# Interleaving the first sequence of an audio tower with the folding of its weights

## The chip, the cores and the metric

The kernel runs on one core of one Trainium2 chip. The metric is the device time of an execution in microseconds, as the median of several runs. A profiled execution of the kernel gives the trace from which the rows below are taken. Its engines are TensorE (PE, with its weight loads as PEld), VectorE (DVE), ScalarE (ACT), GpSimd (POOL) and SyncE (SP), which here only issues transfers.

## The reference

64 sequences of 16384 samples pass through three layers, all in float32: patches become tokens, tokens attend to each other and to eight memory rows, and a mixture of eight experts follows. Cut to what matters:

```python
patches = x[:, :, arange(255)[:, None] * 64 + arange(128)]      # 255 windows of 128 samples per sequence
h = patches @ W1.T @ W2.T + b2                                   # D = 192

n = layernorm(h)
cat = concat([n, memory])                                        # 255 + 8 rows
q, k, v = cat @ Wq + bq, cat @ Wk + bk, cat @ Wv + bv
h = h + (softmax(q @ k.T * D ** -0.5) @ v)[:255] @ Wo + bo

x = layernorm(h)                                                 # 16 groups of 4 sequences
gate, idx = top_k(softmax(x @ w_router), 2)
h = h + sum(gate * relu(x @ wi[e]) @ wo[e])                      # at most C tokens per expert and group
```

## The kernel before

**Three stages.** An opening folds the weights. An attention stage then runs 76 iterations, a pipeline over the 64 sequences in which an iteration t works on the tokens of sequence t, the queries and values of t-1, the softmax of t-2 and the output of t-3, and, from t = 7 on, on the routing of whole groups. Last, an expert stage runs 92 blocks of 384 tokens (`experts`). Each engine has its own instruction stream, written out by hand; they meet only at semaphores, so the order in which an engine's program lists its work is the order in which it does it.

**The opening.** Instead of multiplying each patch by W1, W2 and then Wq, Wk, Wv, the kernel multiplies the weights among each other once ("folds"). In TensorE's order: W2 and Wo are transposed (L678); W1 and W2 are multiplied into `h_w` (L682); the router and b2 are averaged (L685); the centred product `w21c` is transposed (L688); router and Wo are combined (L692); Wq, Wk and Wv are multiplied with `gT` (L696 to L700); three small products with 8 columns follow (L702 to L704); and then, behind a wait for VectorE's `vm_rep` (set_dve 9), the folds into ps_p, ps_s and ps_o (L708 to L713). The helper `fold` records all of them as L671. From ps_p come `q_w` and the last two columns of `h_w`, from ps_s the rows `row_r` and `row_c`, from ps_o `v_w` and `vm_full`. ScalarE and VectorE copy these out (L379 to L389, L514 to L518); `row_*` and `vm_full` are then split into a high and a low part (`row_hi`, `row_lo`, `vm_hi`, `vm_lo`), and VectorE combines the parts into `small_w` (L538 to L542) and `vmem` (L543 to L545). The counter of VectorE's steps, set_dve, has then reached SET_DVE = 17. TensorE, ScalarE and GpSimd all wait for that value before iteration 0 (L723, L390, L342).

**Transfers.** SP issues the weights in the order W2, Wo, Wq, Wk, Wv, W1, all counted by one semaphore, weights_in, and then ten small vectors, all counted by vectors_in: router, b2, four biases, two parts of memory, and the broadcasts of b2 and bo. TensorE waits for all six weights before its first transposes (L667) and for all ten vectors before the averaging (L684). The patches of sequences 0 to 2 follow in the queue. In its iterations SP loads sequence t+3; in iteration 1, behind the load of sequence 4, which waits for pt_ready 1 (L272), it issues the slot table's fill, four fills of zeros and eight junk lists (L288 to L298).

**A sequence's first steps.** TensorE transposes the patches (`patches_in`, L719), ScalarE copies them (`patches_out`, L395), TensorE multiplies them by `h_w` (L732), VectorE adds `h_bias` (L557) and takes mean and variance (L561, L574, L580), GpSimd raises the variance to -1/2 (`rr`, L355), ScalarE scales the patches by it (L432), and VectorE places five small products of `rr` and the tokens into `xyp` (L618 to L644). In the next iteration TensorE transposes `pt` and `xyp` (L741, L751) and multiplies by `small_w`, `q_w` and `v_w` (L778 to L784); ScalarE copies v (L438); then come the scores (L806, L807).

## Time and profile before

| | us |
|---|---|
| median of three runs | 1549.26 |
| the three runs | 1547.3, 1549.26, 1549.73 |
| the profiled execution | 1546.81 |
| its span | 1545.1 |
| TensorE busy | 1454.5 (94% of the span) |
| VectorE busy | 1103.2 (71%) |
| ScalarE busy | 964.2 (62%) |
| GpSimd busy | 1136.9 (74%) |

The span runs from the first to the last instruction that the profiler recorded. The shares are averages over three stages with different limits, so they don't say what holds the opening; for that one reads the instructions in order of time and what ended each idle stretch. In such a row, several instructions of one line and form are merged: "x4" means four of them, the first number is the start of the first, the second the time that they cover together. The text in square brackets tells how long the engine had been idle and what released it. A row of a stretch has its bounds and length, then the busy time and (x count) of PE, PEld, DVE, ACT and POOL, TensorE's granted clock (1.00 is full speed), the DMA engines' busy share and GB/s.

### The profile page before, as it was taken

How to read it: one execution, taken by the hardware profiler on the slowest of the kernel's cores; microseconds unless marked ns; L12 is line 12 of the kernel's file. 1: busy time of each engine (PE TensorE's matmuls, PEld its weight loads, DVE VectorE, ACT ScalarE, POOL GpSimd, SP SyncE). 2: the span in 40 equal slices, each digit the busy share in tenths (PEclk: the TensorE clock that was granted, in tenths of full speed). 3: DMA queues.
4: the chain of work that ended last, by engine and by line, in shares of the span. 5: the costliest groups of instructions: out<-in, count | busy, mean ns of one | idle time of the engine just before them, and what ended most of it. 6: DMA issues, size and time to landing. Idle time of an engine off the chain costs nothing.

```text
span 1545.1 us, 30889 instructions
## 1 busy us (share of the span) xinstructions
PE 1454.5 (94%) x9278; PEld 1409.9 (91%) x9278; DVE 1103.2 (71%) x3112; ACT 964.2 (62%) x2133; POOL 1136.9 (74%) x907
## 2 busy tenths in 40 slices
PE   5899999899991699999999999999999999999996
PEld 4799889799981699999999999999999999999996
DVE  3589999788887466666667676767676767676764
ACT  1578888678871356565656565656566666666663
POOL 2127777677776488878878888878888878887885
PEclk8899999999995799999999999999999999999999
DMA  1356777344533244444444454544444444445453
GB/s 41 117 144 127 151 143 131 79 93 92 97 77 67 70 106 93 106 93 106 93 106 93 106 95 105 95 105 95 105 93 106 95 103 96 105 94 105 94 105 49
DMA packets 171976, 153.64 MB, mean 99 GB/s; under 512 B 56499, under 2 KB 148530, under 8 KB 171811
## 3 DMA queue, kind: packets, MB, share of 16 engines
q0 software_dynamic: 60160, 63.58, 25.9%
q1 hardware_dynamic: 111394, 88.06, 22.0%
q8 instruction: 76, 1.25, 0.4%
q14 instruction: 90, 0.73, 0.3%
q10 hardware_dynamic: 256, 0.02, 0.0%
HBM read 56.90 MB, written 58.49 MB: 75 GB/s over the span
## 4 chain that ended last, share of the span: by engine, by line
PE 66%; issue 0%; DMA 0%; POOL 0%; SPq 0%; DVE 0%; ACT 0%; POOLq 0%
PE ps_hid L1424 31%; PE ps_y L1435 21%; PE ps_y L1437 9%; PE ps_xT L1409 4%; POOL out L1323 0%; DMA xrow<-normalized_tokens,tab 0%; DMA tab<-slot_table 0%; SPq L1292 0%; SPq L1289 0%; DVE xmain_lo L1367 0%; SPq L1297 0%; ACT xmain_hi L1332 0%; DVE xrest_lo L1368 0%; SPq L1287 0%; DVE yrow L1396 0%
## 5 line engine op out<-in xcount | busy, mean ns | idle before, releaser
L1323 POOL DMA_INDIRECT out<-yrow,tab x276 | 438.2, 1588 | 125.1 <-issue 107.1
L1435 PE MATMUL ps_y<-wout,hid_hi 128*128 128x384 f32 x1656 | 483.4, 362 | 0.0
L1311 POOL DMA_INDIRECT xrow<-normalized_tokens,tab x276 | 384.6, 1393 | 96.6 <-issue 72.0
L1388 DVE SCALAR_TENSOR_TENSOR hid_lo<-ps_hid,hid_hi 128x384 fp32r<-128x384 f32 x552 | 307.9, 558 | 198.1 <-ACT hid_hi L1353 198.1
L1437 PE MATMUL ps_y<-wout,hid_lo 128*128 128x192 f32 x1656 | 414.6, 250 | 0.0
L1353 ACT ACTIVATE hid_hi<-ps_hid 128x384 fp32r<-128x384 f32 x552 | 271.7, 492 | 222.2 <-PE ps_hid L1424 222.2
L1437 PEld LDWEIGHTS ps_y<-wout,hid_lo 128*128 128x128 f32 x1656 | 316.4, 191 | 0.0
L1435 PEld LDWEIGHTS ps_y<-wout,hid_hi 128*128 128x128 f32 x1656 | 311.0, 188 | 0.0
L1036 POOL DMA_INDIRECT slot_table<-entry,idx x224 | 224.2, 1001 | 68.1 <-issue 65.6
L1361 ACT ACTIVATE yrow<-ps_y,tab 128x192 f32<-128x192 f32 x276 | 116.5, 422 | 160.3 <-PE ps_y L1437 159.0
L1424 PE MATMUL ps_hid<-xmain_hi,wmain_hi 128*128 128x384 f32 x552 | 187.9, 340 | 2.1 <-DVE xrest_lo L1368 2.1
L1424 PE MATMUL ps_hid<-xrest_lo,wrest 128*128 128x384 f32 x552 | 186.5, 338 | 0.0
L1424 PE MATMUL ps_hid<-xmain_lo,wmain_hi 128*128 128x384 f32 x552 | 185.7, 336 | 0.0
L1424 PE MATMUL ps_hid<-xrest_hi,wrest 128*128 128x384 f32 x552 | 185.4, 336 | 0.0
L1424 PE MATMUL ps_hid<-xmain_hi,wmain_lo 128*128 128x384 f32 x552 | 185.2, 336 | 0.0
L1396 DVE SCALAR_TENSOR_TENSOR yrow<-ps_y,tab,yrow 128x192 f32<-128x192 f32 x276 | 106.4, 413 | 72.9 <-ACT yrow L1361 72.9
L355 POOL TENSOR_TENSOR rr<-vare,half 128x4 f32<-128x4 f32 x68 | 70.6, 1038 | 106.2 <-DVE vare L580 104.7
L1379 DVE TENSOR_TENSOR wout<-wo_all,wout 128x1152 fp32r<-128x1152 f32 x92 | 125.0, 1359 | 0.4 <-issue 0.3
L1373 DVE TENSOR_TENSOR wmain_lo<-wi_main_all,wmain_hi 128x768 fp32r<-128x768 f32 x92 | 88.2, 958 | 51.2 <-ACT wmain_hi L1338 51.2
L1343 ACT ACTIVATE wout<-wo_all 128x1152 fp32r x92 | 107.4, 1167 | 0.0
L1424 PEld LDWEIGHTS ps_hid<-xmain_hi,wmain_hi 128*128 128x128 f32 x552 | 104.1, 189 | 2.6 <-issue 2.5
L1424 PEld LDWEIGHTS ps_hid<-xmain_lo,wmain_hi 128*128 128x128 f32 x552 | 104.4, 189 | 0.0
(285 smaller groups left out, 2674.0 us busy)
## 6 DMA issues: line engine op xcount, KB each, us to landing
wrest<-wi_rest_all SPq DMA_DIRECT2D x92, 384.0 KB, 3.0
out<-h SPq DMA_DIRECT2D x64, 192.0 KB, 4.7
normalized_tokens<-xn SPq DMA_DIRECT2D x64, 192.0 KB
p<-in_x SPq DMA_DIRECT2D x127, 64.0 KB
wo_all<-in_L_ffn_wo SPq DMA_DIRECT2D x8, 576.0 KB
xrow<-normalized_tokens,tab POOLq DMA_INDIRECT x276, 3.3
out<-yrow,tab POOLq DMA_INDIRECT x276
normalized_tokens<-xn SPq DMA_DIRECT2D x64, 64.0 KB
```

The source lines that it names most:

```text
L1036: pool.indirect_dma_start(self.tab_dram, bass.IndirectOffsetOnAxis(ap=self.idx[:, g % 2, i:i + 1], axis=0), self.entry[:, g % 2, i // TPG, ...
L1311: pool.indirect_dma_start(xrow[:, b % 3, j, :], None, xs_dram, bass.IndirectOffsetOnAxis(ap=tab[:, b % 4, j, 0:1].bitcast(I32), axis=0), b ...
L1323: pool.indirect_dma_start(out, bass.IndirectOffsetOnAxis(ap=tab[:, b % 4, j, 0:1].bitcast(I32), axis=0), yrow[:, b % 2, j, :], None, bound ...
L1343: act.activation(wout[:, b % 2, :, 0, :], w.wo[:, bass.ds(at, FT * D)].rearrange("p (f d) -> p f d", f=FT), ACT.Copy).then_inc(wo_hi, 1)
L1353: act.activation(hid[0][:, f, :], ps_h[:, f % 3, 0:TB], ACT.Relu).then_inc(h_hi, 1)
L1361: act.activation(yrow[:, b % 2, j, :], ps_y[:, j, 0:D], ACT.Copy, scale=tab[:, b % 4, j, 1:2]).then_inc(y_half, 1)
L1379: dve.tensor_tensor(wout[:, b % 2, :, 1, :], w.wo[:, bass.ds(at, FT * D)].rearrange("p (f d) -> p f d", f=FT), wout[:, b % 2, :, 0, :].bit ...
L1388: dve.scalar_tensor_tensor(hid[1][:, f, :], ps_h[:, f % 3, 0:TB], 0.0, hid[0][:, f, :].bitcast(F32), ALU.max, ALU.subtract).then_inc(h_lo, 1)
L1396: ins = dve.scalar_tensor_tensor(yrow[:, b % 2, j, :], ps_y[:, j, D:2 * D], tab[:, b % 4, j, 1:2], yrow[:, b % 2, j, :], ALU.mult, ALU.add)
L1424: ins = pe.matmul(ps_h[:, f % 3, 0:TB], ww, xx[:], start=(n == 0), stop=(n == len(terms) - 1))
L1435: pe.matmul(ps_y[:, j, 0:2 * D], slots_f[0], wout[:, b % 2, f, :, :].rearrange("p h d -> p (h d)"), start=(f == 0), stop=False)
L1437: ins = pe.matmul(ps_y[:, j, D:2 * D], slots_f[1], wout[:, b % 2, f, 0, :], start=False, stop=(f == FT - 1))
```

## The change

The opening is put in another order; what is computed stays the same.

- Transfers: W2 and W1 go first, then router and b2, then Wo, then Wq, Wk, Wv, then the other small vectors. W1, W2, Wo and the router's two transfers get semaphores of their own, so that each consumer waits for its own inputs. TensorE waits for all other weights and vectors before the products with Wq, Wk and Wv.
- TensorE transposes the first sequence's patches before the fold into ps_p, and multiplies them by `h_w` between the two pairs of folds into ps_s. The fold into ps_p and each pair get their own step of set_pe.
- ScalarE copies the columns of `h_w` and of `h_bias` first, and scales sequence 0's patches before it splits `vm_full`.
- VectorE sets its masks and constants while it waits, then adds, takes the statistics and the variance of sequence 0, and only then copies `row_c`, `v_w` and `vm_full`. The small products of sequence 0 come ahead of `row_lo_r` and `small_w`; `vm_lo` and `vmem` come last.
- The waits for SET_DVE before iteration 0 are gone on ScalarE and GpSimd. TensorE waits for `small_w` (SET_SMALL) before its first use and for `vmem` (SET_DVE) in iteration 3.

The constants follow: NWEIGHTS is 3, NVECTORS 8, SET_SMALL 19, SET_DVE 22. The hunks left out declare the four new semaphores and replace the steps of iteration t in the loops by calls of the new functions under the condition 0 < t < B.

```diff
@@ -251,14 +256,15 @@
...
     def _(sp):
-        sp.dma_start(w2_sb[:], rows(W2)).then_inc(weights_in, 16)
-        sp.dma_start(wo_x[:, :, 0:D], rows(Wo)).then_inc(weights_in, 16)
+        sp.dma_start(w2_sb[:], rows(W2)).then_inc(w2_in, 16)
+        sp.dma_start(w1_sb[:], rows(W1)).then_inc(w1_in, 16)
+        sp.dma_start(wr_b2[:, :, 0:E], rows(Wr)).then_inc(router_in, 16)
+        with nc.allow_non_contiguous_dma(reason="small vector, once"):
+            sp.dma_start(wr_b2[:, :, E], b2.rearrange("(t p) -> p t", t=2)).then_inc(router_in, 16)
+        sp.dma_start(wo_x[:, :, 0:D], rows(Wo)).then_inc(wo_in, 16)
         for w, d in zip(wqkv_sb, (Wq, Wk, Wv)):
             sp.dma_start(w[:], rows(d)).then_inc(weights_in, 16)
-        sp.dma_start(w1_sb[:], rows(W1)).then_inc(weights_in, 16)
-        sp.dma_start(wr_b2[:, :, 0:E], rows(Wr)).then_inc(vectors_in, 16)
         with nc.allow_non_contiguous_dma(reason="small vectors, once"):
-            sp.dma_start(wr_b2[:, :, E], b2.rearrange("(t p) -> p t", t=2)).then_inc(vectors_in, 16)
             for i, b in enumerate((bq, bk, bv, bo)):
@@ -339,7 +345,6 @@
...
         routing.constants(pool)
-        pool.wait_ge(set_dve, SET_DVE)
 
@@ -375,26 +380,36 @@
...
         act.activation(gqT[:, :, 129], bias_sb[:, 0, :], ACT.Copy, scale=SCALE).then_inc(set_act, 1)
-        act.wait_ge(set_pe, 10)
-        act.activation(q_w[:], ps_p[:, 0, 0:128], ACT.Copy)
-        act.activation(h_w[:, DX:DZ], ps_p[:, 0, 128:130], ACT.Copy)
-        act.activation(v_w[:, DX:VC], ps_p[:, 0, 130:138], ACT.Copy)
-        act.activation(row_r[:, 0:130], ps_s[:, 0, 0:130], ACT.Copy)
-        act.activation(row_r[:, 330:RC], ps_s[:, 0, 130:138], ACT.Copy)
-        act.activation(row_r[:, 130:330], ps_s[:, 0, 138:338], ACT.Copy).then_inc(set_act, 1)
-        act.wait_ge(set_act, 5)
-        act.activation(row_hi[0][:], row_r[:], ACT.Copy)
-        act.wait_ge(set_dve, 10)
-        act.activation(row_hi[1][:], row_c[:], ACT.Copy)
-        act.activation(vm_hi[:], vm_full[:], ACT.Copy).then_inc(set_act, 1)
-        act.wait_ge(set_dve, SET_DVE)
-
         def patches_out(n):
...
 
+        def scaled_patches(n):
+            act.wait_ge(r_ready, n + 1)
+            wait(act, pt_tr, n)
+            for k in range(2):
+                ins = act.activation(pt[:, k, :], p[:, n % 4, k, :], ACT.Copy, scale=rr[:, n % 8, 0, k:k + 1])
+            ins.then_inc(pt_ready, 1)
+
         patches_out(0)
+        act.wait_ge(set_pe, 10)
+        act.activation(h_w[:, DX:DZ], ps_p[:, 0, 128:130], ACT.Copy).then_inc(set_act, 1)
+        act.activation(q_w[:], ps_p[:, 0, 0:128], ACT.Copy)
+        act.activation(v_w[:, DX:VC], ps_p[:, 0, 130:138], ACT.Copy).then_inc(set_act, 1)
+        act.wait_ge(set_pe, 11)
+        act.activation(h_bias[:, DX:DZ], ps_s[:, 0, 128:130], ACT.Copy).then_inc(set_act, 1)
+        act.activation(row_r[:, 0:130], ps_s[:, 0, 0:130], ACT.Copy)
+        act.activation(row_r[:, 330:RC], ps_s[:, 0, 130:138], ACT.Copy)
+        act.activation(row_r[:, 130:330], ps_s[:, 0, 138:338], ACT.Copy).then_inc(set_act, 1)
+        act.wait_ge(set_act, 8)
+        act.activation(row_hi[0][:], row_r[:], ACT.Copy)
+        act.wait_ge(set_dve, 11)
+        act.activation(row_hi[1][:], row_c[:], ACT.Copy).then_inc(set_act, 1)
+        scaled_patches(0)
+        act.wait_ge(set_dve, 12)
+        act.activation(vm_hi[:], vm_full[:], ACT.Copy).then_inc(set_act, 1)
+
         for t in range(ITER):
@@ -482,7 +492,8 @@
...
         dve.wait_ge(set_pe, 6)
-        dve.wait_ge(weights_in, 16 * NWEIGHTS)
+        dve.wait_ge(wo_in, 16)
+        dve.wait_ge(vectors_in, 16 * NVECTORS)
         dve.wait_ge(set_dve, 6)
@@ -508,38 +519,91 @@
...
         ins.then_inc(bo_done, 1)
+        dve.memset(mv[:], 1.0)
+        dve.memset(vmem[:].bitcast(F32), 0.0)
+        dve.memset(vm_full[:, DX:DZ], 1.0)
+        dve.tensor_tensor(masks[:, 0:1], ident[:, Y_AT:Y_AT + 1], ident[:, Y_AT + 2:Y_AT + 3], ALU.add)
+        dve.tensor_tensor(masks[:, 1:2], ident[:, Y_AT + 4:Y_AT + 5], ident[:, Y_AT + 6:Y_AT + 7], ALU.add)
+        diagonal = ident[:, 0:32].rearrange("p (a b m) -> p b a m", b=2, m=MEM)
+        done(dve.tensor_reduce(masks[:, 4:6], diagonal, AX.XY, ALU.add))
         dve.wait_ge(bo_done, 1)
-        dve.wait_ge(set_pe, 10)
-        dve.memset(vm_full[:, DX:DZ], 1.0)
-        dve.tensor_copy(v_w[:, 0:DX], ps_o[:].rearrange("p a b -> p (a b)")[:, 0:DX])
-        dve.tensor_tensor(vm_full[:, 0:DX], ps_o[0:32].rearrange("p a b -> p (a b)")[:, 256:256 + DX], bo_x[0:32, :], ALU.add)
+        dve.wait_ge(set_act, 7)
+
+        def tokens(n):
+            dve.wait_ge(h_mm, n + 1)
+            dve.tensor_tensor(h[:, n % 4, :, :], ps_h[:, 0:2 * DZ].rearrange("p (k d) -> p k d", k=2),
+                              h_bias[:].unsqueeze(1).to_broadcast([128, 2, DZ]), ALU.add).then_inc(h_ready, 1)
+            dve.wait_ge(h_ready, n + 1)
+            for k in range(2):
+                ins = dve.bn_stats(stats[:, 0, k, :], h[:, n % 4, k, 0:D])
+            ins.then_inc(st1, 1)
+
+        def mean_variance(n):
+            dve.wait_ge(st1, n + 1)
+            for k in range(2):
+                ins = dve.bn_aggr(mv[:, n % 8, 0, k, :], stats[:, 0, k, :])
+            ins.then_inc(mv1, 1)
+            dve.wait_ge(mv1, n + 1)
+
+        def variances(t):
+            wait(dve, mv2, t - 3)
+            wait(dve, r_ready, t)
+            dve.tensor_scalar(vare[:], mv[:, t % 8, :, :, 1], EPS, None, ALU.add).then_inc(ve1, 1)
+
+        y = xyp[:, :, Y_AT:Y_AT + 16].rearrange("p k (s i c) -> p k s i c", s=4, i=2)
+        xs = xyp[:, :, X_AT:X_AT + 8].rearrange("p k (s i c) -> p k s i c", s=2, i=2)
+
+        def small_products(n):
+            dve.wait_ge(r_ready, n + 1)
+            wait(dve, xy_tr, n)
+            dve.tensor_copy(y[:, :, :, 0, 0], rr[:, n % 8, 0, :].unsqueeze(2).to_broadcast([128, 2, 4])).then_inc(rhi_ready, 1)
+            dve.tensor_tensor(uk[:], h[:, n % 4, :, DX:DZ], rr[:, n % 8, 0, :].unsqueeze(2).to_broadcast([128, 2, 2]),
+                              ALU.mult).then_inc(uk_ready, 1)
+
+        def small_high(n):
+            dve.wait_ge(rhi_ready, n + 1)
+            dve.tensor_tensor(y[:, :, :, 1, 0], rr[:, n % 8, 0, :].unsqueeze(2).to_broadcast([128, 2, 4]),
+                              y[:, :, :, 0, 0].bitcast(F32), ALU.subtract).then_inc(r1lo_placed, 1)
+            dve.wait_ge(uk_ready, n + 1)
+            dve.tensor_copy(xs[:, :, 0], uk[:].unsqueeze(2).to_broadcast([128, 2, 2, 2])).then_inc(ukhi_ready, 1)
+
+        def small_low(n):
+            dve.wait_ge(ukhi_ready, n + 1)
+            dve.tensor_tensor(xs[:, :, 1], uk[:].unsqueeze(2).to_broadcast([128, 2, 2, 2]), xs[:, :, 0].bitcast(F32),
+                              ALU.subtract).then_inc(xy_ready, 1)
+
+        tokens(0)
+        mean_variance(0)
+        dve.wait_ge(set_dve, 10)
+        variances(0)
+        dve.wait_ge(set_pe, 12)
         dve.tensor_copy(row_c[:, 0:130], ps_s[:, 1, 0:130])
...
         done(dve.tensor_tensor(row_c[:, 130:330], ps_s[:, 1, 138:338], bo_x[:], ALU.add))
-
-        dve.tensor_tensor(masks[:, 0:1], ident[:, Y_AT:Y_AT + 1], ident[:, Y_AT + 2:Y_AT + 3], ALU.add)
-        dve.tensor_tensor(masks[:, 1:2], ident[:, Y_AT + 4:Y_AT + 5], ident[:, Y_AT + 6:Y_AT + 7], ALU.add)
-        blocks = ident[:, 0:32].rearrange("p (a b m) -> p b a m", b=2, m=MEM)
-        dve.tensor_reduce(masks[:, 4:6], blocks, AX.XY, ALU.add)
-        dve.memset(vmem[:].bitcast(F32), 0.0)
-        dve.memset(mv[:], 1.0)
-        dve.wait_ge(set_act, 6)
-        dve.wait_ge(set_dve, 10)
-        dve.tensor_copy(h_bias[:, DX:DZ], row_r[:, 128:130])
-        for i, full in enumerate((row_r, row_c)):
-            dve.tensor_tensor(row_lo[i][:], full[:], row_hi[i][:].bitcast(F32), ALU.subtract)
-        done(dve.tensor_tensor(vm_lo[:], vm_full[:], vm_hi[:].bitcast(F32), ALU.subtract))
-        dve.wait_ge(set_dve, 11)
+        dve.wait_ge(set_pe, 13)
+        dve.tensor_copy(v_w[:, 0:DX], ps_o[:].rearrange("p a b -> p (a b)")[:, 0:DX])
+        done(dve.tensor_tensor(vm_full[:, 0:DX], ps_o[0:32].rearrange("p a b -> p (a b)")[:, 256:256 + DX], bo_x[0:32, :], ALU.add))
+        dve.wait_ge(set_act, 9)
+        done(dve.tensor_tensor(row_lo[1][:], row_c[:], row_hi[1][:].bitcast(F32), ALU.subtract))
+        dve.wait_ge(set_dve, 13)
         dve.wait_ge(pool_set, 8)
...
             for k in range(2):
-                dve.tensor_copy(xyp[:, k, X_AT + 4 * i:X_AT + 4 * i + 4].rearrange("p (i c) -> p i c", i=2),
-                                part[:, 128:130].unsqueeze(1).to_broadcast([128, 2, 2]))
+                ins = dve.tensor_copy(xyp[:, k, X_AT + 4 * i:X_AT + 4 * i + 4].rearrange("p (i c) -> p i c", i=2),
+                                      part[:, 128:130].unsqueeze(1).to_broadcast([128, 2, 2]))
+        done(ins)
+        small_products(0)
+        small_high(0)
+        small_low(0)
+        done(dve.tensor_tensor(row_lo[0][:], row_r[:], row_hi[0][:].bitcast(F32), ALU.subtract))
         done(dve.tensor_scalar(small_w[:], row_hi[0][:].bitcast(F32), masks[:, 0:1], None, ALU.mult))
...
             done(dve.scalar_tensor_tensor(small_w[:], part, mask, small_w[:].bitcast(F32), ALU.mult, ALU.add))
+        assert n_set[0] == SET_SMALL
+        dve.wait_ge(set_act, 10)
+        done(dve.tensor_tensor(vm_lo[:], vm_full[:], vm_hi[:].bitcast(F32), ALU.subtract))
         done(dve.tensor_scalar(vmem[0:32, :], vm_hi[:].bitcast(F32), masks[0:32, 4:5], None, ALU.mult))
@@ -664,24 +699,42 @@
...
         pe.wait_ge(pool_set, 3)
-        pe.wait_ge(weights_in, 16 * NWEIGHTS)
 
...
 
-        for w, bank in ((w2_sb, ps_h[0:DH, 0:2 * D]),
-                        (wo_x, ps_o[0:DH].rearrange("p a b -> p (a b)")[:, 0:2 * D])):
+        def turned(w, bank):
             for k in range(2):
...
                                        ident[0:DH, 0:DH])
-            ins.then_inc(set_pe, 1)
+            return ins
+
+        def patches_in(n):
+            pe.wait_ge(x_loaded[n % 4], 32 * (n // 4 + 1))
+            wait(pe, qT_cp, n - 1)
+            for k in range(2):
+                ins = pe.transpose(ps_xq[:, 0, k * 128:(k + 1) * 128], p[:, n % 4, k, :], ident[:])
+            ins.then_inc(p_tr, 1)
+
+        def tokens(n):
+            pe.wait_ge(pT_cp, n + 1)
+            wait(pe, h_ready, n)
+            for k in range(2):
+                ins = pe.matmul(ps_h[:, k * DZ:(k + 1) * DZ], pT[:, k * 128:(k + 1) * 128], h_w[:], start=True, stop=True)
+            ins.then_inc(h_mm, 1)
+
+        pe.wait_ge(w2_in, 16)
+        turned(w2_sb, ps_h[0:DH, 0:2 * D]).then_inc(set_pe, 1)
+        pe.wait_ge(wo_in, 16)
+        turned(wo_x, ps_o[0:DH].rearrange("p a b -> p (a b)")[:, 0:2 * D]).then_inc(set_pe, 1)
         pe.wait_ge(set_act, 1)
+        pe.wait_ge(w1_in, 16)
         fold(ps_xq[:].rearrange("p a b -> p (a b)")[:, 0:D], [(w1_sb[:, k, :], w2T[:, k, :]) for k in range(2)]).then_inc(set_pe, 1)
         pe.wait_ge(pool_set, 4)
-        pe.wait_ge(vectors_in, 16 * NVECTORS)
+        pe.wait_ge(router_in, 32)
         fold(ps_s[0:DH, 1, 0:E + 1], [(average[:], wr_b2[:, k, :]) for k in range(2)]).then_inc(set_pe, 1)
@@ -691,6 +744,8 @@
...
         ins.then_inc(set_pe, 1)
+        pe.wait_ge(weights_in, 16 * NWEIGHTS)
+        pe.wait_ge(vectors_in, 16 * NVECTORS)
         pe.wait_ge(set_act, 3)
@@ -702,35 +757,27 @@
...
         fold(ps_t[:, 0, 2 * E:3 * E], [(reps[5][:, k, :], wrc[:, k, 0:E]) for k in range(2)]).then_inc(set_pe, 1)
+        patches_in(0)
         pe.wait_ge(set_dve, 9)
...
         out_o = ps_o[:].rearrange("p a b -> p (a b)")
-        fold(ps_p[:, 0, 0:138], [(gqT[:, k, 0:128], gkT[:, k, :]) for k in range(2)])
+        fold(ps_p[:, 0, 0:138], [(gqT[:, k, 0:128], gkT[:, k, :]) for k in range(2)]).then_inc(set_pe, 1)
         for bank, i in ((ps_s[:, 0], 0), (ps_s[:, 1], 1)):
             fold(bank[:, 0:138], [(reps[i][:, k, :], gkT[:, k, :]) for k in range(2)])
-            fold(bank[:, 138:338], [(reps[2 + i][:, k, :], wo_x[:, k, :]) for k in range(2)])
+            fold(bank[:, 138:338], [(reps[2 + i][:, k, :], wo_x[:, k, :]) for k in range(2)]).then_inc(set_pe, 1)
+            if i == 0:
+                pe.wait_ge(bo_done, 1)
+                pe.wait_ge(set_act, 5)
+                tokens(0)
         fold(out_o[:, 0:DX], [(gvT[:, k, 0:128], wo_x[:, k, :]) for k in range(2)])
         fold(out_o[0:32, 256:256 + DX], [(vm_rep[:, k, :], wo_x[:, k, :]) for k in range(2)]).then_inc(set_pe, 1)
-
-        def patches_in(n):
-            pe.wait_ge(x_loaded[n % 4], 32 * (n // 4 + 1))
-            wait(pe, qT_cp, n - 1)
-            for k in range(2):
-                ins = pe.transpose(ps_xq[:, 0, k * 128:(k + 1) * 128], p[:, n % 4, k, :], ident[:])
-            ins.then_inc(p_tr, 1)
-
-        patches_in(0)
-        pe.wait_ge(set_dve, SET_DVE)
         pe.wait_ge(pool_set, 9)
...
         for t in range(ITER):
-            if t < B:
-                n = t
-                pe.wait_ge(pT_cp, n + 1)
-                wait(pe, h_ready, n)
-                for k in range(2):
-                    ins = pe.matmul(ps_h[:, k * DZ:(k + 1) * DZ], pT[:, k * 128:(k + 1) * 128], h_w[:], start=True, stop=True)
-                ins.then_inc(h_mm, 1)
+            if 0 < t < B:
+                tokens(t)
+            if t == 3:
+                pe.wait_ge(set_dve, SET_DVE)
             if 0 <= t - 1 < B:
@@ -772,6 +819,9 @@
...
                 n = t - 1
+                if n == 0:
+                    pe.wait_ge(set_act, 6)
+                    pe.wait_ge(set_dve, SET_SMALL)
                 pe.wait_ge(ptT_cp, n + 1)
```

## Rows read from the trace of the kernel before

**Rows 1.** The page, part 4: the chain that ended last, shares by line.

```profile
PE ps_hid L1424 31%; PE ps_y L1435 21%; PE ps_y L1437 9%; PE ps_xT L1409 4%; POOL out L1323 0%; DMA xrow<-normalized_tokens,tab 0%; DMA tab<-slot_table 0%; SPq L1292 0%; SPq L1289 0%; DVE xmain_lo L1367 0%; SPq L1297 0%; ACT xmain_hi L1332 0%; DVE xrest_lo L1368 0%; SPq L1287 0%; DVE yrow L1396 0%
```

**Rows 2.** Busy time by stretch, attention stage: start and end, length, engines, PEclk, DMA share, GB/s.

```profile
60.00:80.00 20.00, 19.84 (x126) 18.21 (x126) 14.14 (x68) 14.63 (x41) 3.02 (x3) 1.00 0.38 116
...
300.00:320.00 20.00, 16.83 (x89) 15.55 (x90) 13.04 (x64) 13.06 (x36) 14.04 (x15) 0.83 0.33 71
```

**Rows 3.** Instructions in order of time: start, duration, engine, line, operation; the opening until 15 us.

```profile
2.74 0.45 SPq L257 DMA_DIRECT2D wv_sb<-in_L_attn_Wv  x1
...
6.65 0.85 PE L678 MATMUL ps_o<-ident,wo_x 96*96 96x96 f32 x4
...
8.34 0.43 SPq L268 DMA_DIRECT2D bo_x<-in_L_attn_bo  x1
...
10.08 0.46 ACT L370 ACTIVATE w21c<-h_w,wsum 128x192 f32<-128x192 f32 x1 [2.70 <-DVE wsum L478]
...
11.83 0.78 PE L671 MATMUL ps_s<-wr_b,average 96*96 96x9 f32 x4 [2.75 <-DMA bo_x<-in_L_attn_bo]
...
14.18 2.12 PE L671 MATMUL ps_s<-gT,wq_sb 96*96 96x137 f32 x8
```

**Rows 4.** DMA issues until 60 us: count, KB each, median us from issue to landing.

```profile
wv_sb<-in_L_attn_Wv SPq DMA_DIRECT2D x1, 144.0 KB, 2.7
...
bo_x<-in_L_attn_bo SPq DMA_DIRECT2D x1, 96.0 KB, 3.4
```

**Rows 5.** Order of time again: the folds into the bank rows and VectorE's work after them.

```profile
21.52 0.89 PE L671 MATMUL ps_p<-gkT,gqT 96*128 96x138 f32 x4 [0.94 <-DVE vm_rep L504]
...
22.20 1.13 PE L671 MATMUL ps_s<-gkT,rep_q_r 96*128 96x138 f32 x4
...
24.45 1.09 PE L671 MATMUL ps_s<-gkT,rep_q_c 96*128 96x138 f32 x4
...
27.84 0.37 DVE L514 COPY v_w<-ps_o 128x200 f32<-128x200 f32 x1
...
29.90 0.50 DVE L530 TENSOR_TENSOR row_lo_r<-row_r,row_hi_r 128x338 f32<-128x338 f32 x1
...
33.89 0.42 DVE L545 SCALAR_TENSOR_TENSOR vmem<-vm_lo,masks,vmem 32x202 fp32r<-32x202 f32 x1
```

**Rows 6.** Order of time: the first sequences.

```profile
34.87 1.68 PE L732 MATMUL ps_h<-h_w,pT 128*128 128x202 f32 x4 [6.80 <-ACT pT L395]
...
36.59 0.58 DVE L557 TENSOR_TENSOR h<-ps_h,h_bias 128x404 f32<-128x404 f32 x1 [2.28 <-PE ps_h L732]
...
38.47 1.04 POOL L355 TENSOR_TENSOR rr<-vare,half 128x4 f32<-128x4 f32 x1 [28.23 <-DVE vare L580]
...
40.55 1.72 PE L732 MATMUL ps_h<-h_w,pT 128*128 128x202 f32 x4 [3.58 <-ACT pT L395]
...
42.31 0.58 DVE L557 TENSOR_TENSOR h<-ps_h,h_bias 128x404 f32<-128x404 f32 x1 [2.10 <-PE ps_h L732]
...
45.63 0.68 ACT L432 ACTIVATE pt<-p,rr 128x128 f32<-128x128 f32 x2
...
47.81 0.55 PE L806 MATMUL ps_s<-xyT 128*128 128x256 f32 x1 [0.26 <-ACT v L438]
...
49.69 0.85 PE L732 MATMUL ps_h<-h_w,pT 128*128 128x202 f32 x4
...
55.95 0.85 PE L732 MATMUL ps_h<-h_w,pT 128*128 128x202 f32 x4
```

**Rows 7.** Busy time and granted clock by stretch, opening (PEclk is the number after POOL's count).

```profile
20.00:24.00 4.00, 3.06 (x17) 2.96 (x17) 1.65 (x11) 0.00 (x0) 0.00 (x0) 0.75 0.00 0
...
44.00:48.00 4.00, 3.74 (x12) 3.04 (x13) 0.66 (x6) 2.00 (x6) 1.01 (x1) 0.50 0.37 137
...
48.00:52.00 4.00, 2.97 (x14) 2.48 (x14) 2.08 (x7) 1.34 (x5) 0.00 (x0) 0.84 0.66 241
```

**Rows 8.** Order of time: the last group of SP's transfers at its second iteration.

```profile
48.97 5.56 SPq L298 DMA_DIRECT2D junk_rows<-junk_rows_once  x8
```

73 lines of the change are left out of this document (22 added, 51 removed).

## The prediction

> **What bounds the kernel now.** I read the chain of work that ended last first [rows 1]. Its lines (L1409 to L1437) all belong to the expert stage and all are TensorE's. Next come the busy times by stage [rows 2]: in the attention stage TensorE is busy 19.84 of 20 us, and one stretch of 16.83 stands out. So both long stages run at TensorE's pace, and nothing in the diff touches what they do in an iteration. Whatever the change brings must come from the time before 60 us and be handed on whole. Last I read the opening in order of time [rows 3, 5, 6], with the landings and the clock beside it [rows 4, 7]. There TensorE stands still for long stretches: it idles 2.75 us before 11.83 because the last small vector is not there, and does nothing between the last fold and the first tokens at 34.87, while VectorE works alone. The pace of an iteration is read from the starts of the token products, L732: 40.55, 49.69 and 55.95 us [rows 6]. The first took 9.14 us, with a granted clock of 0.50 (1.2 GHz); the next took 6.26 us, as the clock rose to 1.00 (2.4 GHz) between 48 and 52 [rows 7].
>
> **Start of the folding.** Before, TensorE waits for all six weight transfers, then for all ten small vectors. After, its first products need W2 and Wo alone. Wo becomes the fifth transfer. The fifth is now Wv: issued at 2.74, landed 2.7 us later [rows 3, 4], so Wo is there at 5.4. From the Wo transposes (6.65) to the copy of w21c (end 10.54) the rows take 3.89 us, so w21c is there at 9.3; from the averaging fold (11.83) to the first product with Wq (14.18) are 2.35 us [rows 3], so that product could start at 11.6 or sooner. But it now also waits for all of vectors_in, whose last member, bo, is still the sixteenth transfer. It is issued at 8.34 and lands 3.4 us later, 11.74 [rows 3, 4], the moment at which TensorE resumed before. The later of the two counts: 11.8 instead of 14.18, **-2.4 us**. The page of the Trainium skill "DMA: Bandwidth & Descriptors" (section "Anatomy of one DMA — SWDGE (gpsimd) path") gives about 2.0 us plus bytes over 436 GB/s for a transfer, which is 2.2 us for these 96 KB and would end this wait at 10.6; the sum would then be 0.2 us better or a little more, as the chain at 11.6 binds next. The measured 3.4 us disagree with the page.
>
> **Tokens between the folds.** With a shift of -2.4 the fold into ps_p starts at 19.1 (was 21.52), and the next pair, 2.25 us long (22.20 to 24.45) [rows 5], ends at 22.05. The transposes of the first patches, moved ahead of these folds, are two 128-column products of some 0.5 us; they lie in the 0.94 us in which TensorE waited for vm_rep [rows 5]. Without that gap they would cost those 0.5 us. tokens(0) goes in at 22.05 and its sum on VectorE starts 1.72 us later (34.87 to 36.59) [rows 6], at 23.8. It puts some 1.35 us of products at the low clock ahead of the last folds (0.7 at the high one), whose results are thus due at 26.8 (27.84 - 2.4 + 1.35) [rows 5]. From h to the end of rr are 2.92 us (36.59 to 39.51) [rows 6]: rr(0) at 26.7. GpSimd no longer waits for VectorE's end; nothing but rr is queued behind that wait. ScalarE gets more waits; behind them stand only copies of 0.2 to 0.5 us that VectorE and the scaling need, and VectorE's new waits for ScalarE's h_bias and row_hi_c hold the items of the next part.
>
> **VectorE takes the bound.** When the last folds land at 26.8, VectorE still has: v_w and vm_full (0.65), row_lo_c (0.45), four casts (0.3), the five small products of sequence 0 (0.7), then row_lo_r, small_w, vm_lo and vmem. In the old trace row_lo_r to the end of vmem take 4.41 us (29.90 to 34.31) [rows 5], with row_lo_c and the casts among them. So 4.41 + 0.65 + 0.7 = 5.8 us, 5.9 with waits for its own semaphores, and VectorE comes to h of the second sequence at 32.7. Before, that instruction stood at 42.31 [rows 6]: **-9.6 us**. The products that feed it are ready earlier: the scaled patches of sequence 0 at 27.5, the tokens of sequence 1 from 28.3 (12.2 us earlier). So the bound moves from TensorE to VectorE's tail. From h(1) to rr(1) are 2.8 us (35.5). In the old trace ScalarE began the scaling at 45.63, 3.32 us after h, held for half a microsecond by a low-clock product; that hold is gone. From the scaling to the scores are then 1.4 us instead of 2.18 (45.63 to 47.81), as v no longer waits for TensorE: 36.9. The scores take 1.88 us (47.81 to 49.69) [rows 6] to the tokens of sequence 2: 38.8 instead of 49.69, **-10.9 us**.
>
> **TensorE's clock.** Two terms depend on what the chip grants. First, the folds: the clock is 0.75 in the mean of 20 to 24 [rows 7], 1.2 GHz for its second half, after the 0.94 us gap, and the low stretch goes on to about 25.4, where the folds become quick. That is 3.4 us of work, which takes half at full clock, -1.7; tokens(0) then takes 0.65 less, and the products with Wq may profit by 0.7: bounds 0 and -3.1. I take **-1.5**, since the transposes fill half of the gap but don't close it. Second, iteration 2: the clock had risen in time for it [rows 7]. Reached 11 us earlier, with idle stretches ahead of it while VectorE finishes, it may run low. A low iteration costs 9.14 - 6.26 = 2.9 us [rows 6]; bounds 0 and +2.9, I take **+1.3**.
>
> **SP's queue.** Loading sequence 4 waits for the first scaled patches, now at 27.5 instead of 40.2. Behind it stand the zero fills and the eight junk lists, the last of which are issued from 48.97 to 54.53 [rows 8]; the queue should come through about 12.7 us earlier too, at 42. Behind them is the load of sequence 5, needed in iteration 4, near 52: 0 us, with 7 us to spare beyond a landing of about 3. Below nothing it can't go, as nobody waited for these before; the other end is 3 us once, if that load came last.
>
> **Sum:** -10.9 - 1.5 + 1.3 = **-11.1 us**, handed on whole. The profiled execution took 1546.81 us (span 1545.1 and 1.7 around it), so it would take 1535.7. The three others took 1547.3, 1549.26 and 1549.73; the profiled one is 2.45 us under their median, and the middle of all four is 1548.3. From there the result is 1537.2, say **1537.5**. A difference of 0.2% (3 us) is what a measurement of this kernel can tell.
>
> **Rivals.**
> (1) **Full clock throughout.** Both clock terms at their good end, and 0.7 us less for the scores: -10.9 - 3.1 - 0.7 = -14.7, so 1533.6 us. For it: the pause before 14.18 is gone and the folds follow dense products. Against: the gap at 19 remains. Chance 0.17.
> (2) **A longer tail at the low clock.** The terms at their other end give -10.9 + 2.9 = -8.0, 1540.3; with one more microsecond of waits between engines in VectorE's tail, or a bo that lands a microsecond later, 1541.3. For it: the first iteration ran at 0.50 for its whole length [rows 6, 7]. Chance 0.20.
> (3) **Given back later, no change.** Between 300 and 320 us TensorE's busy time falls to 16.83 at a clock of 0.83 [rows 2]: something held the stage once, for 5 us or so. The kernel comes out level if the shifted transfers meet so that this happens twice more: about 1547. Against: it is one stretch in nineteen, and the change alters no order in that stage. Chance 0.04.
> (4) **Slower: the clock stays low in the attention stage.** Each low iteration costs 2.9 us, so with the fourth the gain of 11.1 is gone; six make 1548.3 - 10.9 - 1.5 + 17.4 = 1553.3. For it: TensorE will idle more between 28 and 37 than it did ahead of 49. Against: in the old trace one low iteration was enough to bring the clock back, and it stayed at 1.00 [rows 2, 7]. Chance 0.03.
> (5) **The start doesn't move.** If the first weights land no earlier, since they share the queue with what follows, w21c is late and the 2.4 us are lost: -8.7, 1539.6. Against: 2.7 us for a transfer of that size in that place [rows 4]. Its chance is within that of (2), its time within the range.
> My forecast, -9 to -13, keeps 0.56.
>
> **Range and chances.** 1532.5 to 1543.0 holds the forecast, (1), (2) and 1.2 to 1.7 us of scatter between executions at either end. Faster by over 0.2%: forecast, (1) and (2), 0.93. Within 0.2%: 0.04. Slower: 0.03.
>
> **What would show each step.** The first product with Wq at 11.8, released by the transfer of bo. tokens(0) between the two pairs of row folds at 21 to 22. The first rr to end between 24 and 26.7, not at 39.5. h of sequence 1 right behind the last vmem on VectorE, at 29.6 to 32.7, and the small_w product of sequence 1 held by small_w. The token products of sequence 2 at 35 to 38.8, from there spacings of 6.3 us, and the first expert block earlier by the same amount. The prediction is wrong if clock rows of 0.50 go on beyond the third iteration, if VectorE's h(1) waits for TensorE and not for its own tail, or if the shift at 60 us isn't found again at 440.

## The result and the profile after

The changed kernel takes 1537.58 us in the median of four executions (1536.3 to 1538.24), the kernel before 1549.03 (1547.3 to 1549.73): a ratio of 0.9927, 95% interval 0.991 to 0.9944, or 11.45 us less. The prediction was 1537.5. That the numbers agree to 0.1 us is partly luck, as the terms show below. The profiled execution took 1538.24 us, the slowest of its four, while the profiled one of before, 1546.81, was faster than the other executions of its kernel; so the two traces differ by only 8.6 us.

The chain that ended last is the same (page, part 4; answers to [rows 1]):

```profile
span 1536.5 us, 30891 instructions
PE ps_hid L1474 32%; PE ps_y L1485 21%; PE ps_y L1487 10%; PE ps_xT L1459 4%; POOL out L1373 0%; DMA xrow<-normalized_tokens,tab 0%; DMA tab<-slot_table 0%; SPq L1342 0%; SPq L1339 0%; DVE xmain_lo L1417 0%; SPq L1347 0%; ACT xmain_hi L1382 0%; DVE xrest_lo L1418 0%; SPq L1337 0%; DVE yrow L1446 0%
```

The start of the folding, in order of time (answers to [rows 3]):

```profile
2.75 0.45 SPq L264 DMA_DIRECT2D wo_x<-in_L_attn_Wo  x1
...
5.25 0.88 PE L711 MATMUL ps_o<-ident,wo_x 96*96 96x96 f32 x4 [1.10 <-DMA wo_x<-in_L_attn_Wo]
...
9.43 1.34 PE L705 MATMUL ps_o<-wrc,woT 96*96 96x8 f32 x8
...
12.03 2.11 PE L705 MATMUL ps_s<-gT,wq_sb 96*96 96x137 f32 x8 [1.27 <-issue]
12.14 0.17 DVE L498 COPY wo_x<-ps_o 96x16 f32<-96x16 f32 x1 [3.43 <-DMA bo_x<-in_L_attn_bo]
```

TensorE is done with the router's products at 10.77 and idles 1.27 us. Its row names no releaser, but VectorE's row beside it does: both wait for the transfer of bo. The folds and the first sequences (answers to [rows 5, 6]):

```profile
19.43 0.82 PE L705 MATMUL ps_p<-gkT,gqT 96*128 96x138 f32 x4 [0.67 <-DVE vm_rep L515]
20.04 1.13 PE L705 MATMUL ps_s<-gkT,rep_q_r 96*128 96x138 f32 x4
...
22.30 1.38 PE L726 MATMUL ps_h<-h_w,pT 128*128 128x202 f32 x4
...
23.52 0.64 PE L705 MATMUL ps_s<-gkT,rep_q_c 96*128 96x138 f32 x4
23.82 0.58 DVE L534 TENSOR_TENSOR h<-ps_h,h_bias 128x404 f32<-128x404 f32 x1 [3.68 <-PE ps_h L726]
...
25.62 1.05 POOL L360 TENSOR_TENSOR rr<-vare,half 128x4 f32<-128x4 f32 x1 [15.36 <-DVE vare L551]
...
26.34 0.37 DVE L584 COPY v_w<-ps_o 128x200 f32<-128x200 f32 x1 [0.26 <-PE ps_o L705]
...
31.02 0.55 PE L828 MATMUL ps_xq<-xyT,small_w 128*128 128x256 f32 x1 [1.66 <-DVE small_w L603]
...
31.45 0.42 DVE L609 SCALAR_TENSOR_TENSOR vmem<-vm_lo,masks,vmem 32x202 fp32r<-32x202 f32 x1
31.80 0.56 DVE L534 TENSOR_TENSOR h<-ps_h,h_bias 128x404 f32<-128x404 f32 x1
...
38.12 1.55 PE L726 MATMUL ps_h<-h_w,pT 128*128 128x202 f32 x4
```

The last three groups tell the main thing. VectorE comes to h of the second sequence at 31.80 straight from vmem, without idling, where the old row of that sequence (42.31) says "2.10 <-PE ps_h". TensorE waits 1.66 us for small_w. VectorE's tail is the bound, as forecast. Rows of the same form show TensorE's pace: four passes of 138 columns take 1.13 us at 20.04 (slow) and 0.64 at 23.52 (quick). Ahead of it stands the old gap, now 0.67 us instead of 0.94. The granted clock (answers to [rows 7]; columns as there):

```profile
20.00:24.00 4.00, 4.00 (x19) 4.00 (x18) 0.32 (x3) 1.54 (x8) 0.00 (x0) 0.58 0.00 0
32.00:36.00 4.00, 2.81 (x10) 2.21 (x10) 2.03 (x11) 1.74 (x5) 1.01 (x1) 0.50 0.53 198
36.00:40.00 4.00, 4.00 (x13) 3.53 (x14) 0.99 (x2) 0.85 (x2) 0.00 (x0) 0.50 0.50 178
40.00:44.00 4.00, 3.04 (x19) 2.35 (x18) 2.00 (x12) 2.85 (x9) 1.01 (x1) 0.94 0.13 43
```

**Is the lead handed on?** rr runs once in each iteration, so its starts are a ruler. The lead over the old trace at the rr of the same number (L355 before, L360 after):

| rr number | 1st | 2nd | 3rd | 11th | 21st | 22nd | 40th | 43rd | 67th |
|---|---|---|---|---|---|---|---|---|---|
| before, us | 38.47 | 44.12 | 52.41 | 102.68 | 167.02 | 173.31 | 289.68 | 315.94 | 468.38 |
| lead of after | 12.85 | 10.54 | 10.89 | 10.88 | 10.86 | 9.49 | 9.48 | 8.68 | 8.69 |

For eighteen iterations the lead is constant to 0.03 us. Then it loses 1.37 us in one step and 0.8 us around the 41st. In the step to the 41st rr GpSimd stands still ahead of a store of slot entries, in both kernels. Its row in the timeline of after:

```profile
291.26 0.98 POOL L1086 DMA_INDIRECT slot_table<-entry,idx  x1 [6.22 <-issue]
```

And the row of before at the same place:

```profile
299.80 0.98 POOL L1036 DMA_INDIRECT slot_table<-entry,idx  x1 [5.29 <-issue]
```

### The profile page after: what moved, and what is told of

Same layout as the page of the kernel before. It is cut to its first block, busy times and chain, and to the rows that moved or that the text cites. A ratio compares the mean times of both kernels' runs of the same rounds, so it can differ in the third digit from the quotient of the medians.

```text
span 1536.5 us, 30891 instructions
## 1 busy us (share of the span) xinstructions
PE 1453.6 (95%) x9278; PEld 1409.4 (92%) x9278; DVE 1103.2 (72%) x3111; ACT 964.3 (63%) x2134; POOL 1138.0 (74%) x907
## 4 chain that ended last, share of the span: by engine, by line
PE 66%; issue 0%; DMA 0%; POOL 0%; SPq 0%; DVE 0%; ACT 0%; POOLq 0%
PE ps_hid L1474 32%; PE ps_y L1485 21%; PE ps_y L1487 10%; PE ps_xT L1459 4%; POOL out L1373 0%; DMA xrow<-normalized_tokens,tab 0%; DMA tab<-slot_table 0%; SPq L1342 0%; SPq L1339 0%; DVE xmain_lo L1417 0%; SPq L1347 0%; ACT xmain_hi L1382 0%; DVE xrest_lo L1418 0%; SPq L1337 0%; DVE yrow L1446 0%
## 5 line engine op out<-in xcount | busy, mean ns | idle before, releaser
L360 POOL TENSOR_TENSOR rr<-vare,half 128x4 f32<-128x4 f32 x68 | 70.7, 1040 | 96.0 <-DVE vare L551 94.5
```

## The experiments

The measure for all of them is the start of the 11th rr, ahead of the single losses, and distances within a trace; medians are given beside it. The kernels ran in three groups, each on one chip together with the kernel before. Its median was 1550.68 us beside transfers_only, interleave_only, vmem_late and tail_longer, 1547.79 beside rows_apart, filled_gaps, combined and after_again, and 1548.62 beside rows_apart_2, filled_gaps_2, combined_2 and after_third.

**The two halves of the change.** transfers_only is the kernel before with the new order of transfers and the new semaphores:

```diff
-        sp.dma_start(w2_sb[:], rows(W2)).then_inc(weights_in, 16)
-        sp.dma_start(wo_x[:, :, 0:D], rows(Wo)).then_inc(weights_in, 16)
+        sp.dma_start(w2_sb[:], rows(W2)).then_inc(w2_in, 16)
+        sp.dma_start(w1_sb[:], rows(W1)).then_inc(w1_in, 16)
...
-        pe.wait_ge(weights_in, 16 * NWEIGHTS)
+            pe.wait_ge(w2_in if w is w2_sb else wo_in, 16)
```

> The kernel before with the new order of transfers and their own semaphores, and nothing else. Theory (two parts that add up: the start of the folding, 2.2 us, and the interleaving): the first product with Wq starts at 12.0 instead of 14.18, everything up to the eleventh rr (before 102.68, changed kernel 91.80) moves by the same 2.2 us, so it starts at 100.5, and the time is about 1546.9. Rival (the start is covered by something later, and the interleaving brings all): the Wq product moves but the eleventh rr stays within 0.5 us of 102.7. Rival (the earlier start is what brings most, as it also shifts the clock): the eleventh rr moves by 5 us or more.

Measured: the first product with Wq at 12.33, the 11th rr at 100.58 (2.10 earlier), the median 1548.12, 2.6 us less (ratio 0.9984, 0.9973 to 0.9996). The products with Wq start 1.85 us earlier and the 11th rr 2.10, so the start of the folding is handed on in full; both rivals fall.

interleave_only is the changed kernel with the old order of transfers and these waits:

```diff
         pe.wait_ge(w2_in, 16)
+        pe.wait_ge(wo_in, 16)
+        pe.wait_ge(weights_in, 16 * NWEIGHTS)
+        pe.wait_ge(w1_in, 16)
         turned(w2_sb, ps_h[0:DH, 0:2 * D]).then_inc(set_pe, 1)
...
         pe.wait_ge(router_in, 32)
+        pe.wait_ge(vectors_in, 16 * NVECTORS)
```

> The changed kernel with the old order of transfers and the old waits for all of them, so that the folding starts as late as before. Theory: the first product with Wq at about 14.2; h of the second sequence at 34.0, behind the last vmem on VectorE; the eleventh rr at 94.0, 8.7 us before the old one; time about 1540. Rival (the interleaving needs the early start, as TensorE is the bound): less than 6 us at the eleventh rr.

Measured: Wq at 14.25, the 11th rr at 93.87 (8.81 earlier), the median 1540.01, 10.7 us less (0.9929, 0.9913 to 0.9945). h of the second sequence came at 35.67, later than expected, because TensorE didn't become quick before 27 us in this trace (a row at 22.70 takes 1.13 us). The halves' leads of 2.10 and 8.81 add up to 10.91, and the changed kernel had 10.88. That the sum fits so closely has luck in it, as the repeats below show, but the split is clear within some 1.5 us: one fifth from the transfers, four fifths from the interleaving. By the medians the halves are 2.6 and 10.7 us, 13.2 together, beside 11.5 to 12.6 for the changed kernel on other chips; the intervals are too wide to call that a difference.

**VectorE's tail.** vmem_late takes three instructions out from ahead of h of the second sequence; tail_longer puts two in.

```diff
-        dve.wait_ge(set_act, 10)
-        done(dve.tensor_tensor(vm_lo[:], vm_full[:], vm_hi[:].bitcast(F32), ALU.subtract))
...
+        def memory_values():
+            dve.wait_ge(set_act, 10)
+            done(dve.tensor_tensor(vm_lo[:], vm_full[:], vm_hi[:].bitcast(F32), ALU.subtract))
...
             if 0 < t < B:
                 small_low(t)
+            if t == 1:
+                memory_values()
```

> The changed kernel, but VectorE makes vm_lo and vmem (three instructions, 0.97 us from 30.83 to 31.80) after its work for the second sequence instead of ahead of it. Theory (VectorE's tail sets when h of the second sequence comes): h at 30.8 instead of 31.80, the second rr 1.0 us earlier (32.6), the scores and the tokens of the third sequence 1.0 us earlier (37.1), and the eleventh rr 0.7 to 1.1 us earlier (90.9); time 1 us less. Rival (TensorE's products of sequence 1, which end at 34.2 at the low clock, are the bound): the second rr moves, the tokens of the third sequence by less than 0.3 us. Rival (the scaling waits for qT at 32.84): no more than 0.9 us can be had.

```diff
+        dve.tensor_tensor(idle_a[:], row_r[:], row_c[:], ALU.add)
+        dve.tensor_tensor(idle_b[:], row_r[:], row_c[:], ALU.add)
         dve.wait_ge(set_act, 10)
```

> The changed kernel with two needless additions of 338 columns (about 0.5 us each, 0.42 apart) on VectorE between small_w and vm_lo. Theory (VectorE's tail is the bound): h of the second sequence 0.85 to 1.0 us later (32.7), and so is each later step, the eleventh rr at 92.7. Rival (another engine bounds): below 0.3 us at the eleventh rr.

The absolute places are blurred by the pace of the folds, so the distance from h of the first to h of the second sequence is read. It is 7.98 us in the changed kernel (23.82 to 31.80). In vmem_late it is 7.01 (24.17 to 31.18), in tail_longer 8.99 (25.50 to 34.49). Read as places, the expectations missed: h of the second sequence was to come at 30.8 and 32.7 in the two. VectorE's rows in the timeline of vmem_late:

```profile
24.17 0.58 DVE L534 TENSOR_TENSOR h<-ps_h,h_bias 128x404 f32<-128x404 f32 x1 [3.68 <-PE ps_h L730]
...
30.69 0.57 DVE L603 SCALAR_TENSOR_TENSOR small_w<-row_lo_c,ident,small_w 128x338 fp32r<-128x338 f32 x1
31.18 0.57 DVE L534 TENSOR_TENSOR h<-ps_h,h_bias 128x404 f32<-128x404 f32 x1
```

And those of tail_longer:

```profile
25.50 0.58 DVE L536 TENSOR_TENSOR h<-ps_h,h_bias 128x404 f32<-128x404 f32 x1 [4.29 <-PE ps_h L730]
...
33.10 0.51 DVE L608 TENSOR_TENSOR idle_b<-row_r,row_c 128x338 f32<-128x338 f32 x1
...
34.15 0.42 DVE L613 SCALAR_TENSOR_TENSOR vmem<-vm_lo,masks,vmem 32x202 fp32r<-32x202 f32 x1
34.49 0.56 DVE L536 TENSOR_TENSOR h<-ps_h,h_bias 128x404 f32<-128x404 f32 x1
```

One microsecond less work gives 0.97 us, one more costs 1.01 (7.98 to the one side and the other), and h of the second sequence follows the instruction ahead of it without idle time in both. The distance in the changed kernel's repeats is 8.14 and 7.98, in the five other traces with this tail 7.98 to 8.29 (interleave_only, and rows_apart and filled_gaps twice each), and in combined and combined_2 below, which have vmem_late's edit, 7.02 and 7.01. That VectorE's tail sets this step is shown. That each microsecond also reaches the 11th rr is not shown by these two (90.47 and 93.84, beside 90.49 to 93.00 in the three traces of the changed kernel); pairs of traces at an equal pace show it, below. The medians, 1538.2 and 1539.02, don't tell.

**The start of the products with Wq.** rows_apart:

```diff
-NVECTORS = 8
+NVECTORS = 6
...
-            sp.dma_start(dst, vec.rearrange("(a d) -> a d", a=1).to_broadcast([128, D])).then_inc(vectors_in, 16)
+            sp.dma_start(dst, vec.rearrange("(a d) -> a d", a=1).to_broadcast([128, D])).then_inc(rows_in, 16)
...
         dve.memset(mv[:], 1.0)
+        dve.wait_ge(rows_in, 32)
```

> The changed kernel with a semaphore of its own for the two broadcasts (b2 and bo over 128 partitions), for which only VectorE waits, before its masks; TensorE, ScalarE and VectorE wait for the six other vectors before the products with Wq. Theory (the landing of the broadcast bo holds the start of these products): they start at 10.8, right behind the products of the router and Wo (10.77), instead of 12.03, and h of the second sequence and the eleventh rr come 1.2 us earlier (30.6 and 90.6). Rival (the transposing load of memory is as late): no change at the start. Rival (the earlier start only shifts where the clock falls): the start moves by 1.2 and the eleventh rr by less than 0.5.

```profile
9.53 1.34 PE L707 MATMUL ps_o<-wrc,woT 96*96 96x8 f32 x8
10.72 2.12 PE L707 MATMUL ps_s<-gT,wq_sb 96*96 96x137 f32 x8
...
20.09 1.13 PE L707 MATMUL ps_s<-gkT,rep_q_r 96*128 96x138 f32 x4
...
23.52 0.64 PE L707 MATMUL ps_s<-gkT,rep_q_c 96*128 96x138 f32 x4
23.82 0.58 DVE L536 TENSOR_TENSOR h<-ps_h,h_bias 128x404 f32<-128x404 f32 x1 [4.08 <-PE ps_h L728]
```

The landing of bo did hold the start: without it the products begin 1.3 us earlier, with no idle time ahead of them. But h of the first sequence came at 23.82, to the hundredth where it was, and the 11th rr at 91.78 (median 1535.41). All folds until 23.5 went at the slow pace. So my second rival held in this trace: the start moved and the pace took it back. The median is no lower than that of the changed kernel on the same chip, 1535.22. The repeat:

> The same kernel as rows_apart. In its first trace the products with Wq began 1.3 us earlier (10.72), but they and the folds went at the slow pace to 23.4, and the eleventh rr stood at 91.78, as in the changed kernel. Theory (execution's luck hid the 1.3 us): with another first quickening the eleventh rr moves off 91.78, to 90.5 or less if it comes before 19 us. Rival (something else takes up the 1.3 us, such as the landing of bo): again 91.8, with an idle stretch of TensorE behind the products with Wv.

Measured: start 10.67, slow folds again until about 24, h of the first sequence at 23.98, 11th rr at 90.49, median 1535.77. The 11th rr moved by 1.29 us, as the theory had it only for folds that are quick early, although the folds were as slow; it came from the scores and the third sequence's tokens at full clock this time. There is no idle stretch behind the products with Wv. Whether the 1.3 us are handed on when the pace is equal can't be told from these two alone; the pairs below tell it.

**The pace itself.** filled_gaps adds needless products of 192 columns where TensorE idles:

```diff
+        def fill(n):
+            for _ in range(n):
+                pe.matmul(ps_p[:, 0, 0:D], ident[:], w21c[:], start=True, stop=True)
...
         patches_in(0)
+        fill(2)
         pe.wait_ge(set_dve, 9)
...
+            if t == 1:
+                pe.wait_ge(set_act, 6)
+                fill(3)
...
                 if n == 0:
+                    fill(5)
                     pe.wait_ge(set_act, 6)
                     pe.wait_ge(set_dve, SET_SMALL)
...
+                if n == 0:
+                    fill(3)
                 pe.wait_ge(xT_cp, n + 1)
```

> The changed kernel with needless products of 192 columns into ps_p where TensorE idles in the opening: two before the fold into ps_p, three before the tokens of the second sequence, five before small_w is used, three before the first scores. Theory (the two clock terms are real): the granted clock stays 1.00 from 18 to 40 us, the folds and the first sequence's tokens come 1.5 us sooner, VectorE's h of the second sequence at about 30.3 instead of 31.80, the tokens of the third sequence 2.2 us earlier at 35.9, and the eleventh rr 2.5 to 3.2 us earlier (about 89). Rival (the low clock is covered by VectorE's tail): h of the second sequence moves by less than 0.5 and the eleventh rr by 1.4 at most, from the scores and the third iteration alone. Rival (the products themselves delay the folds): the eleventh rr later than 91.8.

Measured: h of the second sequence at 34.10, the 11th rr at 93.48, later than without them; the median was 1534.38. The expectation failed in this trace. TensorE had no idle stretch from 12.2 us until 30.3, yet its products didn't become quick before 25.1:

```profile
19.34 1.00 PE L705 MATMUL ps_t<-wrc,rep_bo 96*128 96x8 f32 x4
...
22.85 1.13 PE L705 MATMUL ps_s<-gkT,rep_q_r 96*128 96x138 f32 x4
23.77 1.53 PE L705 MATMUL ps_s<-wo_x,rep_v_r 96*128 96x200 f32 x4
25.10 0.88 PE L726 MATMUL ps_h<-h_w,pT 128*128 128x202 f32 x4
```

No gap made these folds slow; they had not been quick yet. The same kernel in another execution:

> The same kernel as filled_gaps. In its first trace the folds went at the slow pace to 25.2 us, though TensorE had no idle stretch from 12.2 on, and the eleventh rr stood at 93.48. Theory (that was where this execution's first quickening fell): in this trace it falls elsewhere, and if before 19 us, the eleventh rr is at 89 or earlier. Rival (the needless products themselves keep it slow or delay the folds): again 93.5.

Measured: the products quick from about 16 us and quick to the end of the folds, h of the first sequence at 21.75, the 11th rr at 87.94, median 1536.3:

```profile
17.50 0.59 PE L705 MATMUL ps_t<-wrc,rep_bo 96*128 96x8 f32 x4
...
19.61 0.63 PE L705 MATMUL ps_s<-gkT,rep_q_r 96*128 96x138 f32 x4
20.09 0.84 PE L705 MATMUL ps_s<-wo_x,rep_v_r 96*128 96x200 f32 x4
20.76 0.85 PE L726 MATMUL ps_h<-h_w,pT 128*128 128x202 f32 x4
```

The same kernel differs by 5.54 us between two executions at the 11th rr. The changed kernel, repeated:

> The changed kernel once more, for a second trace. In the first one the lead over the kernel before was 10.89 us at the eleventh rr, then 9.49 from the twenty-second on and 8.68 from the forty-third. Theory (these losses are single events that differ between executions): the eleventh rr again at 91.8, and other losses at other places; the lead at the end between 8 and 12. Rival (the change causes them): the same loss of 1.4 us at the twenty-second rr (7.7 us between it and the one before).

> The changed kernel once more. So far its eleventh rr stood at 91.80 and 90.49. Theory (the first quickening falls differently in each execution): once more another place, between 88 and 94. Rival (the kernel fixes it): 91.8 or 90.5. Time about 1537 if the chip is as before, 11 to 12 below the kernel before.

Measured: the 11th rr at 90.49 and 93.00 (91.80 in the first trace), medians 1535.22 and 1537.11, 12.6 and 11.5 us below the kernel before. I had expected 91.8 again for the first repeat; for the second, another place, and that held. In after_third TensorE doesn't reach the quick pace until the first sequence's tokens, and there is no gap ahead of ps_p, as TensorE comes there too late to wait:

```profile
18.94 1.00 PE L705 MATMUL ps_t<-wrc,rep_bo 96*128 96x8 f32 x4
20.25 1.13 PE L705 MATMUL ps_p<-gkT,gqT 96*128 96x138 f32 x4
21.17 1.13 PE L705 MATMUL ps_s<-gkT,rep_q_r 96*128 96x138 f32 x4
22.09 1.54 PE L705 MATMUL ps_s<-wo_x,rep_v_r 96*128 96x200 f32 x4
23.42 1.45 PE L726 MATMUL ps_h<-h_w,pT 128*128 128x202 f32 x4
24.71 0.64 PE L705 MATMUL ps_s<-gkT,rep_q_c 96*128 96x138 f32 x4
```

**What the fourteen traces say together of the pace** (the twelve runs, after, and the kernel before; the rows are those of the products from Wv to the last fold):

| | traces | quick from, us | gap ahead of ps_p | pace of the row folds | first product with Wq to h of the first sequence |
|---|---|---|---|---|---|
| quick early, gap filled | combined, combined_2, filled_gaps_2 | 15 to 16 | none | quick | 9.9 to 10.2 us |
| quick early, gap open | after, after_again, vmem_late (before, transfers_only: no tokens between the folds) | 16.5 to 18.5 | 0.67 to 0.95 us | slow again within 2 us of the gap | 11.8 to 11.95 us |
| quick late | after_third, rows_apart, rows_apart_2, tail_longer, interleave_only, filled_gaps | 23.4 to 27.3 | none | slow | 13.1 to 13.3 us |

(filled_gaps's own distance is 13.9 with the needless products in it.) So two things are at work. Whether the first quickening comes early or late is the execution's: the changed kernel has it early twice and late once, filled_gaps once each, and the start of the products with Wq doesn't sort the traces (10.5 to 14.2 us in the early ones, 10.7 to 14.3 in the late). rows_apart was late twice and combined early twice, and two traces can't tell that from chance. Once it has come early, the gap at 19 us decides: all five with the gap fell back, none of the three with needless products in its place did. The other fillings run behind the last fold (from 24.43 us on in filled_gaps_2), so up to there this filling is all that sets filled_gaps_2 apart from the changed kernel.

**Does each step reach the 11th rr?** The way from the first product with Wq to the 11th rr falls into five parts: to h of the first sequence, from there to h of the second, to the third sequence's tokens (with the interleaving 5.2 us at the quick pace, 6.3 at the slow, 5.7 in two traces with both), to the fourth's (6.25 at the quick pace, 6.93 where it begins slow), and on to the 11th rr. The last part is 46.7 us in all fourteen traces, to 0.05. So traces at an equal pace can be compared. combined and filled_gaps_2 are quick from the folds on: combined starts 1.33 us earlier and has a tail that is 0.96 shorter, and its 11th rr is 2.25 earlier. rows_apart and after_third are late and slow at the same steps: rows_apart starts 1.09 earlier, and its 11th rr is 1.22 earlier. Both edits are thus handed on to the 11th rr when the pace is equal.

The loss of 1.4 us at the 22nd rr came in neither repeat of the changed kernel. But it stands at the same iteration in transfers_only, tail_longer and vmem_late, with steps of 7.7, 8.3 and 10.1 us instead of 6.3. So it comes in some executions only, at one place, and without the interleaving as well; its cause is open. All four have the new order of transfers and the one trace of the kernel before lacks the step, so it isn't shown that it comes without the change. The long step at the 41st rr came in all fourteen traces, 11.1 to 13.3 us instead of 6.3, the kernel before's with 11.1 among them. This one doesn't need the change.

**All three edits.** combined has the edits of vmem_late, rows_apart and filled_gaps, as shown above, in one kernel.

> The changed kernel with vmem late, the broadcasts on a semaphore of their own, and the gaps filled. Theory (the terms add up, as each shortens another part of one chain): 1.0 + 1.2 + 2.8 = 5.0 us, the eleventh rr at 86.8, time about 1532.5. Rival (they share one cover, TensorE's products of sequence 1): less than 3 us.

> The same kernel as combined, for a second trace and a firmer time beside the changed kernel on one chip. In the first trace its eleventh rr stood at 85.69 and its products went at the quick pace from about 14.9 us on. Theory (the three edits shorten one chain, each by 1 us or so, and the moment at which TensorE's products first quicken differs between executions by some us, whatever the kernel): the eleventh rr between 85.5 and 91, and the time 2 to 4 us below the changed kernel's. Rival (the edits fix the moment): again within 0.3 us of 85.69.

Measured: the 11th rr at 85.69 and 85.87, leads of 17.0 and 16.8 us beside 9.7 to 12.2 of the changed kernel's three traces; h to h 7.02 and 7.01 us. The first is 6.1 us ahead of the changed kernel's first trace, not 5.0: 1.49 from the start, 1.90 from the folds, 0.96 from the tail, 1.08 from the scores and 0.68 from the third iteration. The second lies within 0.3 us of the first, as the rival said, and also in the theory's range, so the pair doesn't tell them apart. The medians were 1532.55 and 1535.17, beside 1535.22 and 1537.11 of the changed kernel on the same chips, 2.7 and 1.9 us less. Against the kernel before the ratios were 0.9901 (0.9885 to 0.9918) and 0.9909 (0.9894 to 0.9924), and the changed kernel's 0.9919 (0.9902 to 0.9936) and 0.9924 (0.991 to 0.9937). The intervals overlap, so the gain over the changed kernel has the right sign both times but isn't settled by the times. In both traces the products quickened by 15.6 us at the latest, which is put down to the execution as above, and stayed quick, which is the filling's. By the table a late execution of combined would be worth some 3 us less at the 11th rr; none was seen in a trace. By itself filled_gaps has medians 0.8 us below the changed kernel's on the same chips, both times (1534.38 beside 1535.22, 1536.3 beside 1537.11), which is less than the intervals can tell.

## Why the prediction was right, step by step

| step | predicted | first trace | other traces of the changed kernel |
|---|---|---|---|
| first product with Wq | 11.8 | 12.03 | 12.17, 11.81 |
| tokens(0) | 22.05 | 22.30 | 22.43, 23.42 |
| h of the first sequence | 23.8 | 23.82 | 24.12, 25.01 |
| end of the first rr | 26.7 | 26.67 | 26.97, 27.86 |
| last folds on VectorE (v_w) | 26.8 | 26.34 | 26.80, 27.53 |
| h of the second sequence | 32.7 | 31.80 | 32.26, 32.99 |
| tokens of the third sequence | 38.8 before the clock terms | 38.12 | 37.49, 39.32 |
| lead from then on | 11.1 | 10.89 | 12.2, 9.7 |

**Start.** The gate was named rightly and mis-sized by 0.2 us: bo took 3.6 us to land this time, not 3.4. Over all the traces it took 3.4 to 3.9 us. The page of the Trainium skill "DMA: Bandwidth & Descriptors" (section "Anatomy of one DMA — SWDGE (gpsimd) path") states its 2.0 us plus bytes over 436 GB/s for transfers that GpSimd issues; bo is issued by SyncE. So my estimate of 2.2 us from it was off, and I was wrong to say that the measured time disagrees with the page. The chain that would bind next was ready at 10.77, not 11.6: my bound counted the averaging fold, which had left the path. So there was more to be had than I said.

**VectorE takes the bound.** Right in place, and shown by vmem_late and tail_longer. The tail from v_w to h took 5.46 us (26.34 to 31.80) instead of 5.9: v_w and vm_full 0.56 instead of 0.65, the small products 0.58 instead of 0.7, the rest 4.32 instead of 4.41, and the 0.1 for waits wasn't needed.

**TensorE's clock.** This is the step with the false bounds. First term, the folds: I took -1.5, "since the transposes fill half of the gap". They left 0.67 us of it, and the pace fell as before. So up to h the term was about 0 in two traces; behind h the pace was back for the next fold, 0.64 us at 23.52 instead of 1.09, which is 0.45 of my 1.5. The bad end, 0, was wrong too: I took the old trace's folds as the worst case and didn't think of an execution that quickens late. My 12.0 us from Wq to h (11.8 to 23.8) stand beside 11.8 and 11.95, but 13.2 in the third. The good end, -3.1, was too good: from the first product with Wq to h of the second sequence the first trace took 19.77 us and filled_gaps_2, quick throughout, 17.86, so full clock was worth 1.9. The second term, 1.3 us for a slow third sequence, came to 0.68 us in two traces (leads 11.57 at its tokens, 10.89 from then on) and 0 in one. The bound of 2.9 us for it was too wide: the slow iteration took 6.93 us instead of 6.25, as the clock was back within it. At the third sequence's tokens my sum stood at -10.9 - 1.5 = -12.4 and the trace at -11.57, 0.8 short; then 1.3 was to be given back and 0.68 was, 0.6 less. These errors of opposite sign brought -11.1 within 0.2 us of the 10.89 measured, in the middle of a spread of 2.5 us; another execution gives 9.7 or 12.2.

**SP's queue.** The junk lists ended at 41.66 and the load of sequence 5 followed at 41.70; 42 was predicted, and nobody waited.

**Handed on whole.** Right for the mechanism, and shown by transfers_only. But at the 67th rr, beyond the 440 us at which I had wanted to find the shift again, the first trace had 8.7 of its 10.9 us. An execution's own losses between the 11th and the 67th rr, 2.2 us in this trace, 5.8 in tail_longer and 7.3 in vmem_late, are larger than most edits of this size. The median of four absorbed them: 11.45 us less, beside 8.6 between the two traces. My correction from the profiled execution to the middle of all four was needed; from the profiled one alone I would have said 1535.7.

**Rivals.** (1), full clock throughout at -14.7 us, is what filled_gaps_2 shows, with a lead of 14.74 at the 11th rr, and no trace of the changed kernel: what I had against it, the gap that remains, is what kept two of the three from it. (2) had the sign of after_third (9.7). (3) has its events, but the one at the 41st rr comes without the change as well, and none cancels the gain. (4) didn't occur; in all fourteen traces the ruler steps 6.2 to 6.3 us from the third rr to the fourth. (5) fell with transfers_only.

## What to carry to other kernels

Where a stage ends because one engine's list of small steps is done, ask of each step when its result is first used, and put what starts the long chain ahead of the rest; then price the list again, since that engine becomes the bound. Count transfers by who waits for them, and look at the last member of each group: here two broadcasts that nobody needed yet held the start by 1.3 us. A short gap in front of TensorE cost more than its length through the clock here, 1.9 us for 0.67, and filling only a part of it bought next to nothing. For an edit of a few microseconds read distances inside a trace and repeat the trace, as places after the start of a kernel differed by up to 5.5 us between executions of one kernel.

## What the runs showed of the hardware

**TensorE's first quickening falls differently in each execution, and in two groups.** Read from the durations of one form of product, it came at 15 to 18.5 us in eight traces and at 23.4 to 27.3 in six, in between in none, with one and the same kernel in both groups (the changed kernel, and filled_gaps). The trace's first record of the clock, which begins with that rise, stands 4.0 to 5.2 us behind the first product with Wq in the eight, and 12.6 to 13.7 us behind it in the six. In filled_gaps TensorE had been at work without a pause for some 13 us before it. And after a stop of 0.67 to 0.95 us behind an early quickening the slow pace came back in five traces of five.

**The granted clock's column reads 1.00 until the first change is recorded**, even where products go at the slow pace. In rows_apart the folds of 138 columns took 1.13 us at 20.09 and 0.64 at 23.52, while the column doesn't change:

```profile
20.00:22.00 2.00, 2.00 (x9) 2.00 (x8) 0.00 (x0) 0.41 (x3) 0.00 (x0) 1.00 0.00 0
22.00:24.00 2.00, 2.00 (x11) 2.00 (x11) 0.18 (x1) 1.13 (x5) 0.00 (x0) 1.00 0.00 0
```

In the opening the duration of one form of product tells the clock, and the column doesn't. My reading of [rows 7] was right for 20 to 24 us, where a fall had been recorded.

**A stop in GpSimd's stores is common to all.** GpSimd's stop inside the 41st iteration, 5.3 and 6.2 us in the rows above, stands at the same iteration in every trace (5.3 to 7.4 us), wherever that falls in time. Its cause wasn't looked for.
